# Heads of 32 rows, four scores abreast and the shift as a bias in a two-attention layer

## The chip, the cores and the metric

One core of a Trainium2 chip runs the whole layer in one program. The metric is the device time of the program in microseconds. The core has the engines PE (matmul), ACT (functions of one operand, here the exps), DVE and POOL (elementwise work) and SP, which here issues most of the transfers. Each engine works through its own list of instructions in order and waits on semaphores; transfers run on DMA engines, 16 for the core.

## The reference

2048 rows of 128 numbers go through a causal attention and then through a block with a second, full attention and a mixture of experts. Both attentions have 16 heads of 8.

```python
# attention 1: q, k rotated by position, causal, output projection, residual, layernorm
scores = q @ k.T / sqrt(8); masked above the diagonal
x = layernorm(x + softmax(scores) @ v @ Wo)
# block: attention 2 on layernorm(x), full
y = x + softmax(q2 @ k2.T / sqrt(8)) @ v2 @ Wproj
# experts: each row takes the one expert that its gate chooses (argmax of 8)
out = y + gelu(layernorm(y) @ W1[e]) @ W2[e]
```

## The kernel before, in words

**Tiles and steps.** The 16 heads are worked in four groups (G) of four (HG). Queries come in four blocks of 512 (NB, BLK), keys in 16 tiles of 128. A step is one key tile for one group and one query block: PE makes four score matmuls (keys by queries, 128x512 each, the operand pair key_rows and query_rows), ACT takes the exp of two heads at a time (two instructions of 128x1024, L862), and PE multiplies the exps by the values, 16 matmuls of 128x256. The scores of the next steps are issued ahead of the values of this one. Attention 1 is causal and has 4, 8, 12 and 16 steps a group for its four query blocks; on the diagonal the tiles are narrower (768, 512 or 256 columns an exp) and POOL masks them. Attention 2 has 16 steps for every group and block. There are 832 exps in all.

**Rows of a head.** q and k are each split in a high and a low part (NP = 2), and a head's score is the sum over all four products of parts: 4 x 8 = 32 rows of contraction. A 33rd row holds the shift of the softmax for each query, against a row of ones in key_rows. Two heads lie at partitions 0 and 64, so two score matmuls run side by side, then the next two. To come into this layout, the split parts go from SBUF to a scratch in memory (to_scratch, L312, 512 KB) and are read back: key_rows (L321) as four DMAs into 16 partitions each, query_rows (L329) as eight DMAs into 8 partitions each. The parts have two slots, so the third block's parts wait until the first block's writes have gone. The shift row of a query block is computed on DVE (row bounds from norms, a low estimate from subsampled scores, a check and, where the check fails, an exact path), and goes into query_rows by a small DMA (shift_row, L339).

**Orders.** SP issues the transfers in program order: first the inputs, then the small weights that later parts need (semaphore ld_e: output projection, second projections, gate, norms), then for each block of attention 1 the writes and reads of rows, and so on. PE, DVE and POOL have side work (projections for attention 2, expert matmuls, norms), which is put at hand-written step positions within the attention loops. Projections of attention 2 for blocks 0 to 2 are made during attention 1. Those of the last block can only be made when attention 1 has ended: between the attentions the last block's sums go through normalization, output projection, layernorm, the second projections, the bounds, and the way through memory before attention 2 begins. During attention 2's blocks 1 to 3, PE also runs the experts (six rounds per block, ACT does one tanh each, L876).

Of the kernel before, what the change touches and what calls it, by code (L numbers as in the profile page):

```python
# [42 lines left out]
KR = ROWS + 1  # L43
HALF = 64
PAIRS = H // 2
# [4 lines left out]
HG = H // G  # L50
SCALE = float(1.0 / np.sqrt(DK))
VW = DK + 1
NSUB = 64
LEAD = 4

UNDER = 64.0 / SCALE
SPAN = 124.0 / SCALE


# [9 lines left out]
SHIFT_AT = {1: (None, 5, 6, 8, 9), 2: (None, 17, 21, 23, 25)}  # L71
LOWS_AT = tuple(range(4, 12))
SIDE1_AT = {
# [3 lines left out]
}  # L77
KDMA, QDMA = 16 * 2 * NP, 16 * 2 * NP * NP


def steps_of(causal, qb):

    return TB * (qb + 1) if causal else S // P

# [14 lines left out]
def general_group(causal, qb):  # L99

    return G - 2 if causal and qb == 0 else G - 1


def first_step(causal, qb):
    return sum(G * steps_of(causal, b) for b in range(qb))


def build(nc, xT_d, x_d, wa_d, wo_d, wqkv_d, wproj_d, ln1w_d, ln1b_d, ln2w_d, ln2b_d, gw_d, gb_d,
          w1_d, w2_d, cos_d, sin_d, ident_d, blk_d, cmask_d, iota_d, kc_d, out_d):
    ctx = ExitStack()  # L110
    with ctx:
# [6 lines left out]

        KA = sb("key_rows", [P, PAIRS * S], F32R)
        QA = sb("query_rows", [P, 2 * PAIRS * BLK], F32R)  # L120
        QS = sb("query_rows_apart", [P, 2, P], F32R)

        parts = sb("parts", [P, 4 * NP * BLK])
        q3 = parts[:, 0:2 * NP * BLK].rearrange("p (s j t) -> p s j t", s=2, j=NP)
        k3 = parts[:, 2 * NP * BLK:].rearrange("p (s j t) -> p s j t", s=2, j=NP)
        W1 = parts
        V = sb("values", [P, (S // P) * H * VW])
        Pr = sb("probs", [P, 2, HG, BLK])
# [5 lines left out]
        v2 = early[:, 0:S].rearrange("p (k h d) -> p k h d", k=S // P, h=H)  # L134
# [11 lines left out]
        accs, attT = qr, kr  # L146

# [10 lines left out]
        stage = sb("expert_stage", [P, 7, HID])  # L158
# [7 lines left out]
        def slots(t):  # L166
# [7 lines left out]
        cmask = sb("cmask", [P, P])  # L174
        masked = sb("masked", [P, P])
# [5 lines left out]
        mnat = sb("row_max", [P, TB, H])  # L181
        mpart = sb("row_max_parts", [P, 2])
        nq = sb("q_norms", [P, S // P, H])
        low = sb("row_low", [P, S // P, H])
        bound = sb("row_bound", [P, S // P, H])
        shf = sb("row_shift", [P, S // P, H])

        sw = [r.rearrange("p (k h) -> p k h", h=H) for r in (
            zb[:, 0:2, :].rearrange("p i d -> p (i d)"), zb[:, 2:4, :].rearrange("p i d -> p (i d)"), hT[:, 0:2 * D])]
        kmx = sb("k_norm_max", [H, 2])  # L190
        kdg = sb("k_norm_diag", [H, H])
        kmb = sb("k_norm_rows", [P, H])
        oks = sb("row_ok", [P, 2])
        negc = sb("neg_shift", [H, S], BF16)
        negf = sb("neg_shift_final", [H, BLK])
# [11 lines left out]
        kc = bound.rearrange("p k h -> p (k h)")  # L207
# [3 lines left out]
        before = masked  # L211
        wide, small = (t.rearrange("p k h -> p (k h)") for t in (nq, low))
# [4 lines left out]
        ints = shf.rearrange("p k h -> p (k h)").bitcast(I32)  # L217
# [4 lines left out]
        k_scratch = nc.dram_tensor("k_scratch", (2, NP, DK, H, S), F32, kind="Internal").ap()  # L222
        q_scratch = nc.dram_tensor("q_scratch", (2, NP, DK, H, S), F32, kind="Internal").ap()

        ps = ctx.enter_context(nc.psum_tensor("ps", [P, 8, BLK], F32))

        sums, ps6, ps7 = ps[:, 6, :], ps[:, 6, :], ps[:, 7, :]
        ps7r = ps7.rearrange("p (i d) -> p i d", i=TB)  # L230


        ld_a, ld_w, ld_x, ld_e = (sem(n) for n in ("ld_a", "ld_w", "ld_x", "ld_e"))
        ld_b = [sem(f"ld_b{b}") for b in range(NB)]
        ld_m, ld_k, z_clear = sem("ld_m"), sem("ld_k"), sem("z_clear")
        init, ones_set, rows_set = sem("init"), sem("ones_set"), sem("rows_set")
        dch, pch = sem("dve_chain"), sem("pool_chain")
        A = {}
        for a in (1, 2):
            s = {}  # L240
            for n in ("q_proj", "k_proj", "v_proj", "q_taken", "k_taken", "v_taken", "q_split", "k_split",
                      "sq_q", "sq_k", "nk_mm", "nk_max", "kdiag", "kmb_mm", "nq_mm", "nq_taken",
                      "shift", "shiftT", "negc", "ok", "ok_mm", "flag", "final",
                      "S", "exp", "pv", "evac", "recip", "pt", "norm", "post_t", "post_e", "post_p",
                      "post_x"):
                s[n] = sem(f"a{a}_{n}")
            for n in ("gen_s", "gen_f", "gen_d"):
                s[n] = [sem(f"a{a}_{n}{b}") for b in range(NB)]


            for n in ("k_rows", "q_rows", "parts_out"):
                s[n] = [sem(f"a{a}_{n}{b}") for b in range(2)]
            s["c_row"] = sem(f"a{a}_c_row")
            A[a] = s
        dg_seen = sem("dg_seen")
        A[1]["dg"] = sem("a1_cut")
        for n in ("k_sum", "q_sum", "q_cut"):
            A[1][n] = sem(f"a1_{n}")
        k_early = sem("k_rows_early")
        z, zT, hTs, kbd, low_mm, low_taken, v_moved = (  # L260
            sem(n) for n in ("a2_z", "a2_zT", "a2_hT", "k_blockdiag_set", "low_mm", "low_taken", "v_moved"))
# [16 lines left out]
        KAv = KA[:, :].rearrange("p (h t) -> p h t", h=PAIRS)  # L278
        QAv = QA[:, :].rearrange("p (s h t) -> p s h t", s=2, h=PAIRS)
        kaf, qaf = KAv.bitcast(F32), QAv.bitcast(F32)  # L280
        Vv = V[:, :].rearrange("p (k h w) -> p k h w", h=H, w=VW)

        def rounded(p3, b):

            return p3[:, b % 2, 0, :].bitcast(F32R)
# [5 lines left out]
        def _(sp):  # L291
# [10 lines left out]
            sp.wait_ge(ones_set, 1)  # L302
            for t, s in ((cmask, cmask_d), (wo, wo_d), (wqkv, wqkv_d), (wproj, wproj_d), (gw, gw_d),
                         (iota, iota_d), (gb, gb_d)):
                sp.dma_start(t[:, :], s).then_inc(ld_e, 16)
            for n, s in enumerate((ln1w_d, ln1b_d, ln2w_d, ln2b_d)):
                sp.dma_start(ln[:, n:n + 1], s).then_inc(ld_e, 16)
            sp.dma_start(xn[:, :, :], x_d.rearrange("(t p) d -> p t d", p=P)).then_inc(ld_x, 16)

            def to_scratch(a, p3, scratch, b):  # L310

                sp.dma_start(scratch[a - 1, :, :, :, b * BLK:(b + 1) * BLK].rearrange("j d h t -> (d h) j t"),  # L312
                             p3[:, b % 2]).then_inc(A[a]["parts_out"][b % 2], 16)
# [9 lines left out]
            def query_rows(a, b):  # L323
                src = q_scratch[a - 1, :, :, :, b * BLK:(b + 1) * BLK].rearrange("j d (p two) t -> two j d p t", two=2)
                for half in range(2):
                    for i in range(NP):
                        for j in range(NP):
                            r = half * HALF + (i * NP + j) * DK
                            sp.dma_start(qaf[r:r + DK, b % 2, :, :], src[half, i]).then_inc(A[a]["q_rows"][b % 2], 16)  # L329
# [1218 lines left out]
```

## Time and profile before

| | us |
|---|---|
| runs of the kernel | 1042.5, 1058.0, 1059.2 |
| median | 1058.0 |
| the profiled execution, its own time | 1042.2 |
| its span in the profile | 1040.4 |
| PE busy | 886.2 (85%) |
| ACT busy | 797.4 (77%) |
| DVE busy | 367.8 (35%) |
| POOL busy | 230.9 (22%) |

The profile is that of one execution. The page gives, for each engine, the time it was busy, and for each group of instructions its line, operation and tiles, its number, the busy time with the mean of one in ns, and the idle time of the engine just before them with what ended it. The timeline gives single instructions (or runs of like ones, as x32) with their start and duration. Windows give each engine's busy time in a stretch.

### The profile page before, as it was taken

How to read it: one execution, taken by the hardware profiler on the slowest of the kernel's cores; microseconds unless marked ns; L12 is line 12 of the kernel's file. 1: busy time of each engine (PE TensorE's matmuls, PEld its weight loads, DVE VectorE, ACT ScalarE, POOL GpSimd, SP SyncE). 2: the span in 40 equal slices, each digit the busy share in tenths (PEclk: the TensorE clock that was granted, in tenths of full speed). 3: DMA queues.
4: the chain of work that ended last, by engine and by line, in shares of the span. 5: the costliest groups of instructions: out<-in, count | busy, mean ns of one | idle time of the engine just before them, and what ended most of it. 6: DMA issues, size and time to landing. Idle time of an engine off the chain costs nothing.

```text
span 1040.4 us, 24426 instructions
## 1 busy us (share of the span) xinstructions
PE 886.2 (85%) x9822; PEld 394.6 (38%) x9822; DVE 367.8 (35%) x1022; ACT 797.4 (77%) x908; POOL 230.9 (22%) x361
## 2 busy tenths in 40 slices
PE   5586999999998954999999999999999999993261
PEld 2242444344443422343334444444444444442031
DVE  5551453421431034320005233254332453334562
ACT  7164789799998932899999988989889898981330
POOL 6341212111100111000001233114232132331243
PEclk9787999999999976999999999999999999997565
DMA  8795013010025225900020000211000010000101
GB/s 248 152 136 122 2 42 44 1 42 3 2 67 77 32 31 93 178 22 2 3 40 14 17 2 3 39 30 37 2 3 17 12 37 3 2 11 16 36 1 36
DMA packets 30258, 43.03 MB, mean 41 GB/s; under 512 B 3904, under 2 KB 14656, under 8 KB 30144
## 3 DMA queue, kind: packets, MB, share of 16 engines
q1 hardware_dynamic: 28576, 37.75, 18.3%
q0 software_dynamic: 1536, 3.67, 1.2%
q8 instruction: 79, 1.29, 0.5%
q14 instruction: 35, 0.29, 0.1%
q10 hardware_dynamic: 32, 0.03, 0.0%
HBM read 28.73 MB, written 12.45 MB: 40 GB/s over the span
## 4 chain that ended last, share of the span: by engine, by line
PE 71%; DVE 9%; DMA 7%; ACT 5%; issue 4%; SPq 2%; POOL 1%; POOLq 0%; ACTq 0%; DVEq 0%
PE ps L437 66%; DMA k_scratch<-parts 4%; ACT probs L862 4%; PE ps L442 3%; PE ps L694 2%; DMA query_rows<-neg_shift_final 1%; SPq L329 1%; ACT squares_blockdiag L876 1%; SPq L321 1%; DVE ln_stats L1079 1%; DVE squares_blockdiag L1371 1%; DVE ln_newton L1072 1%; DVE ln_newton L1074 1%; DVE ln_newton L1073 1%; POOL z_rows L1012 0%
## 5 line engine op out<-in xcount | busy, mean ns | idle before, releaser
L862 ACT ACTIVATE probs<-ps 128x1024 f32<-128x1024 f32 (+3 forms) x832 | 742.8, 1005 | 109.8 <-PE ps L437 107.1
L437 PE MATMUL ps<-probs,values 128*9 128x256 f32 (+1 forms) x6528 | 432.0, 378 | 2.1 <-issue 1.0
L437 PE MATMUL ps<-query_rows,key_rows 33*128 33x512 f32 (+3 forms) x1664 | 330.0, 459 | 28.7 <-DMA query_rows<-neg_shift_final 14.5
L437 PEld LDWEIGHTS ps<-probs,values 128*9 128x9 f32 x6528 | 144.2, 90 | 214.2 <-issue 111.1
L437 PEld LDWEIGHTS ps<-query_rows,key_rows 33*128 33x128 f32 x1664 | 139.8, 188 | 213.3 <-ACT probs L862 116.5
L972 POOL TENSOR_SCALAR_AFFINE_SELECT probs<-probs 128x256 f32<-128x256 f32 x128 | 53.3, 417 | 265.6 <-ACT probs L862 263.5
L1005 POOL COPY expert_stage<-early_late 128x512 f32 x72 | 45.3, 665 | 163.5 <-PE ps L437 163.5
L1227 DVE COPY q_rotated<-ps 128x512 f32<-128x512 f32 x32 | 22.1, 690 | 153.5 <-PE ps L437 153.4
L986 POOL DMA_INDIRECT z_sorted<-z_rows,row_shift x16 | 15.8, 990 | 228.8 <-issue 168.9
L1001 POOL COPY expert_stage<-parts 128x512 f32 x72 | 47.9, 707 | 44.7 <-PE ps L437 39.1
L937 ACT ACTIVATE expert_stage<-parts 128x512 f32 x24 | 15.1, 630 | 49.8 <-DVE row_shift L1366 27.5
L1317 DVE TENSOR_REDUCE row_low<-ps 128x8 f32<-128x512 f32 x32 | 22.1, 691 | 75.1 <-PE ps L437 75.1
L1234 DVE RECIPROCAL recip<-ps 128x16 f32<-128x16 f32 x32 | 8.2, 257 | 90.3 <-PE ps L442 90.3
L1398 DVE COPY k_work<-ps 128x512 f32<-128x512 f32 x24 | 16.5, 689 | 63.6 <-PE ps L694 63.6
L437 PE MATMUL ps<-expert_stage,k_work 128*32 128x128 f32 x576 | 29.3, 301 | 4.1 <-issue 2.3
L437 PEld LDWEIGHTS ps<-expert_stage,k_work 128*32 128x32 f32 x576 | 24.3, 122 | 14.1 <-issue 7.6
L437 PE MATMUL ps<-early_late,w_attn 128*128 128x512 f32 x32 | 20.4, 795 | 10.4 <-DMA early_late<-in_sin 7.0
L437 PE MATMUL ps<-early_late,k_work 128*32 128x128 f32 x192 | 29.0, 301 | 0.0
L442 PE MATMUL ps<-ident,z_rows 128*128 128x128 f32 x32 | 6.5, 336 | 26.4 <-DVE z_rows L1263 13.5
L437 PE MATMUL ps<-expert_stage,h_cols 128*32 128x512 f32 x128 | 20.2, 709 | 4.4 <-ACT expert_stage L937 3.3
L894 ACT ACTIVATE parts<-k_work 128x512 fp32r<-128x512 f32 x4 | 2.5, 630 | 26.8 <-POOL k_work L955 22.4
L437 PEld LDWEIGHTS ps<-early_late,k_work 128*32 128x32 f32 x192 | 22.6, 122 | 0.0
(168 smaller groups left out, 630.0 us busy)
## 6 DMA issues: line engine op xcount, KB each, us to landing
query_rows<-q_scratch SPq DMA_DIRECT2D x64, 128.0 KB
key_rows<-k_scratch SPq DMA_DIRECT2D x20, 256.0 KB, 7.7
q_scratch<-parts SPq DMA_DIRECT2D x8, 512.0 KB, 3.5
k_scratch<-parts SPq DMA_DIRECT2D x8, 512.0 KB, 3.7
key_rows<-k_scratch SPq DMA_DIRECT2D x16, 192.0 KB, 6.8
parts<-in_w SPq DMA_DIRECT2D x1, 2048.0 KB, 18.3
early_late<-in_w SPq DMA_DIRECT2D x8, 256.0 KB, 5.9
early_late<-z_sorted SPq DMA_DIRECT2D x4, 384.0 KB, 3.1
```

The source lines that it names most:

```text
L437: return nc.tensor.matmul(out, l, r, start=start, stop=stop, skip_group_check=True)
L442: last = nc.tensor.transpose(out[0:m, i * P:(i + 1) * P], rows(i), ident[:, :])
L694: last = nc.tensor.transpose(ps[:, side_bank(b, k), c * P:(c + 1) * P], xg[r % 2][:, c * P:(c + 1) * P], ident[:, :])
L862: nc.scalar.activation(Pr[:, i % 2, 2 * p:2 * p + 2, lo:BLK], score_banks(t, p)[:, :, lo:BLK], ACT.Exp, scale=SCALE).then_inc(s["exp"], 1)
L937: nc.scalar.activation(w1s[g], W1[:, bass.ds(e * HID, HID)], ACT.Copy).then_inc(m_w1, 1)
L972: nc.gpsimd.affine_select(out=at, in_=at, compare_op=ALU.is_ge, fill=0.0, base=0, pattern=[[0, 2], [1, P]], channel_multiplier=-1).then_in ...
L986: nc.gpsimd.indirect_dma_start(out=z_sorted, out_offset=bass.IndirectOffsetOnAxis(ap=dest[:, i:i + 1], axis=0), in_=zb[:, i, :], in_offset ...
L1001: nc.gpsimd.tensor_copy(w1s[g], W1[:, bass.ds(e * HID, HID)]).then_inc(m_w1, 1)
L1005: nc.gpsimd.tensor_copy(w2s[g], W2[:, bass.ds(e * HID, HID)]).then_inc(m_w2, 1)
L1227: copy(accs[:, :], sums).then_inc(s["evac"], 1)
L1317: mark(nc.vector.tensor_reduce(low[:, t, hs], ps7.rearrange("p (h t) -> p h t", t=NSUB), AX.X, ALU.max), low_taken, 2 * b * TB + n + 1)
L1398: mark(copy(hTs2[:, :], side), m_taken, n)
```

## The change

What it does:

- The contraction of a head is exactly 32 rows. Four heads lie at partitions 0, 32, 64 and 96, and a step's four score matmuls are issued side by side. All four wait until the last exp of two steps earlier is done (before, the first two waited for an exp one earlier).
- The shift is no row any more but the bias operand of ACT's exp, one number per head pair and block of bounds, from norms of keys and queries. A check flags where this bound doesn't do, and then PE, ACT and DVE branch to an exact path (general). The rows of ones, the shift rows and their casts are gone; the low estimate subsamples 32 instead of 64 (NSUB).
- A part is written to scratch twice, so that scratch holds all 32 rows of a head, and rows are read back by one DMA for all 128 partitions (rows_in): 1 MB for a block of keys or queries of all groups.
- The parts have four slots, and nothing waits for their writes. Attention 2 has a values tile of its own.
- SP's order changes: the writes and reads of rows for attention 1's blocks come right behind the inputs, and the loads of ld_e behind them. DVE waits for ld_e ahead of the attention loop.
- Attention 2's first query block runs groups 0 and 1 over key tiles 0 to 11 first, keeps the sums (sums_so_far), then does tiles 12 to 15 of both, then groups 2 and 3. The preparation of the last block stands at step positions in this query block (PREP_AT[3]). The early key rows (k_early, 768 KB a group) are read during attention 1, the late ones (k_late, 1 MB) when the last block's keys are written.

```diff
-KR = ROWS + 1
-HALF = 64
+OLD = (NB - 1) * TB
+            if a == 2 and qb == 0:
+                spans = [(0, 0, OLD), (1, 0, OLD), (0, OLD, T), (1, OLD, T), (2, 0, T), (3, 0, T)]
...
+            def keys_out(a, b):
+                sp.wait_ge(A[a]["k_split"], b + 1)
+                for i in range(NP):
+                    sp.dma_start(k_scratch[a - 1, i, :, :, :, b * BLK:(b + 1) * BLK].rearrange("j d h t -> (d h) j t"),
+                                 k3[:, b]).then_inc(k_out[b], 16)
...
+            def rows_in(dst, scratch, a, g0, g1, t0, t1):
+                src = scratch[a - 1].rearrange("i j d (g f) t -> f (i j d) g t", f=HG)
+                return sp.dma_start(dst, src[:, :, g0:g1, t0:t1])
+            def first_key_rows(b):
+                sp.wait_ge(k_out[b], 32)
+                rows_in(kaf[:, :, b * BLK:(b + 1) * BLK], k_scratch, 1, 0, G, b * BLK, (b + 1) * BLK).then_inc(k_rows[b], 16)
+            def query_rows(a, b):
+                sp.wait_ge(q_out[b], 32 * a)
+                rows_in(qaf[:, b % 2], q_scratch, a, 0, G, b * BLK, (b + 1) * BLK).then_inc(q_rows[b % 2], 16)
+            keys_out(1, 0)
+            queries_out(1, 0)
+            first_key_rows(0)
+            query_rows(1, 0)
+            keys_out(1, 1)
+            queries_out(1, 1)
+            first_key_rows(1)
+            query_rows(1, 1)
+            keys_out(1, 2)
+            first_key_rows(2)
+            keys_out(1, 3)
+            first_key_rows(3)
+            queries_out(1, 2)
+            queries_out(1, 3)
+            for t, s in ((wo, wo_d), (wqkv, wqkv_d), (wproj, wproj_d), (gw, gw_d), (iota, iota_d), (gb, gb_d)):
                 sp.dma_start(t[:, :], s).then_inc(ld_e, 16)
...
-            def key_rows(a, pairs, t0, t1, done):
-                src = k_scratch[a - 1].rearrange("j d (p two) t -> two (j d) p t", two=2)
-                for half in range(2):
-                    for i in range(NP):
-                        r = half * HALF + i * NP * DK
-                        sp.dma_start(kaf[r:r + NP * DK, pairs, t0:t1], src[half, :, pairs, t0:t1]).then_inc(done, 16)
...
+            rows_in(kaf[:, :, OLD * P:S], k_scratch, 2, 0, G, OLD * P, S).then_inc(k_late, 16)
+            queries_out(2, NB - 1)
...
+            dve.wait_ge(ld_e, 16 * 10)
```

## Rows read from the trace of the kernel before

**Rows 1.** Page: busy time of each engine; the costliest group.

```profile
PE 886.2 (85%) x9822; PEld 394.6 (38%) x9822; DVE 367.8 (35%) x1022; ACT 797.4 (77%) x908; POOL 230.9 (22%) x361
...
L862 ACT ACTIVATE probs<-ps 128x1024 f32<-128x1024 f32 (+3 forms) x832 | 742.8, 1005 | 109.8 <-PE ps L437 107.1
```

**Rows 2.** Timeline of ACT, attention 2: start us, us, what [idle before].

```profile
479.76 29.44 ACT L862 ACTIVATE probs<-ps 128x1024 f32<-128x1024 f32 x32 [0.26 <-PE ps L437]
509.46 29.44 ACT L862 ACTIVATE probs<-ps 128x1024 f32<-128x1024 f32 x32 [0.26 <-PE ps L437]
```

**Rows 3.** Timeline of PE, attention 2, where PE is behind.

```profile
709.68 0.73 PE L437 MATMUL ps<-query_rows,key_rows 33*128 33x512 f32 x4
...
710.35 1.05 PE L437 MATMUL ps<-probs,values 128*9 128x256 f32 x16
...
711.33 0.73 PE L437 MATMUL ps<-query_rows,key_rows 33*128 33x512 f32 x4
```

**Rows 4.** Timeline of ACT: tanh rows of the experts.

```profile
592.57 0.65 ACT L876 ACTIVATE squares_blockdiag<-squares_blockdiag 128x512 f32<-128x512 f32 x1
...
619.00 0.63 ACT L876 ACTIVATE squares_blockdiag<-squares_blockdiag 128x512 f32<-128x512 f32 x1
...
631.86 0.63 ACT L876 ACTIVATE squares_blockdiag<-squares_blockdiag 128x512 f32<-128x512 f32 x1
...
727.61 0.65 ACT L876 ACTIVATE squares_blockdiag<-squares_blockdiag 128x512 f32<-128x512 f32 x1
```

**Rows 5.** Timeline of ACT: where blocks and their last groups begin and end.

```profile
57.52 3.35 ACT L862 ACTIVATE probs<-ps 128x1024 f32<-128x1024 f32 x4 [2.67 <-PE ps L437]
...
95.95 1.96 ACT L862 ACTIVATE probs<-ps 128x1024 f32<-128x1024 f32 x2 [10.45 <-PE ps L437]
...
146.65 3.77 ACT L862 ACTIVATE probs<-ps 128x1024 f32<-128x1024 f32 x4 [0.64 <-PE ps L437]
...
161.25 3.77 ACT L862 ACTIVATE probs<-ps 128x1024 f32<-128x1024 f32 x4 [0.32 <-PE ps L437]
...
230.89 3.77 ACT L862 ACTIVATE probs<-ps 128x1024 f32<-128x1024 f32 x4 [0.32 <-PE ps L437]
...
252.00 3.77 ACT L862 ACTIVATE probs<-ps 128x1024 f32<-128x1024 f32 x4 [0.32 <-PE ps L437]
...
346.30 3.77 ACT L862 ACTIVATE probs<-ps 128x1024 f32<-128x1024 f32 x4 [0.32 <-PE ps L437]
...
373.68 0.38 ACT L862 ACTIVATE probs<-ps 128x256 f32<-128x256 f32 x1 [0.22 <-PE ps L437]
...
412.58 3.77 ACT L862 ACTIVATE probs<-ps 128x1024 f32<-128x1024 f32 x4 [14.16 <-PE ps L437]
...
539.16 11.32 ACT L862 ACTIVATE probs<-ps 128x1024 f32<-128x1024 f32 x12 [0.26 <-PE ps L437]
```

**Rows 6.** The chain that ended last, at the start: start us, us, what.

```profile
21.19 3.73 DMA k_scratch<-parts
24.93 0.68 SPq L321
...
33.68 18.22 DMA k_scratch<-parts
```

**Rows 7.** Windows: from:to, us, busy of five engines, PEclk, DMA share, GB/s.

```profile
22.50:24.50 2.00, 0.00 (x0) 0.00 (x0) 2.00 (x4) 0.00 (x0) 0.65 (x1) 0.72 0.97 370
28.00:33.00 5.00, 1.02 (x4) 0.38 (x4) 4.48 (x17) 0.01 (x1) 0.87 (x1) 0.50 1.08 136
38.00:47.00 9.00, 6.87 (x28) 3.44 (x27) 4.64 (x9) 2.27 (x5) 4.10 (x3) 0.86 0.54 76
...
161.75:162.20 0.45, 0.45 (x6) 0.19 (x2) 0.00 (x0) 0.45 (x2) 0.00 (x0) 1.00 0.49 187
```

**Rows 8.** Timeline of DVE between the attentions: largest key norm, flag.

```profile
397.08 0.68 DVE L1118 TENSOR_REDUCE k_norm_max<-ps 16x1 f32<-16x512 f32 x1 [0.16 <-PE ps L437]
...
406.50 0.15 DVE L1172 CAST flags<-ps 1x1 int32<-1x1 f32 x1 [0.44 <-PE ps L437]
```

More of the change, by code:

```diff
@@ L42 @@
 ROWS = NP * NP * DK
-KR = ROWS + 1
-HALF = 64
-PAIRS = H // 2
 BLK = 512
@@ L96, with general_tiles @@
 OPS = len(IN_SHADE)
[L99 to L105, printed above, removed]
+def general_tiles(a, qb):
+    banks = qb + 1 if a == 1 else NB
+    return banks, sum(b + 1 if a == 1 else NB for b in range(qb))
 def build(nc, xT_d, x_d, wa_d, wo_d, wqkv_d, wproj_d, ln1w_d, ln1b_d, ln2w_d, ln2b_d, gw_d, gb_d,
@@ L323, in query_rows @@
[L323 to L329, printed above, removed]
+            sp.dma_start(cmask, cmask_d).then_inc(ld_c, 16)
@@ L590, in scores @@
-            def scores(s, slot, g, kt_at, t, lo, p):
-                if 2 * t + p:
-                    pe.wait_ge(s["exp"], 2 * t + p)
-                for hh in range(2):
-                    rows = slice(hh * HALF, hh * HALF + KR)
-                    pair = g * HG // 2 + p
-                    last = mm(score_banks(t, p)[:, hh, lo:BLK], KAv[rows, pair, kt_at:kt_at + P], QAv[rows, slot, pair, lo:BLK])
-                last.then_inc(s["S"], 1)
-            def values(a, step, p):
-                s, n = A[a], step["n"]
-                t, i, lo = step["t"], step["i"], step["lo"] // P
-                pe.wait_ge(s["exp"], 2 * t + p + 3)
+                turn_taken()
@@ new lines, in scores @@
+            def scores(step):
+                r, t = step["r"], step["t"]
+                for p in range(2):
+                    if 2 * t + p:
+                        pe.wait_ge(exp, 2 * t + p)
+                    if p == 0 and t:
+                        pe.wait_ge(exp, 2 * t + 1)
+                    for hh in range(2):
+                        rows = slice((2 * p + hh) * ROWS, (2 * p + hh + 1) * ROWS)
+                        last = mm(score_banks(t, p)[:, hh, step["lo"]:BLK],
+                                  KAv[rows, r["g"], step["kt"] * P:(step["kt"] + 1) * P],
+                                  QAv[rows, r["qb"] % 2, r["g"], step["lo"]:BLK])
+                    last.then_inc(S_set, 1)
@@ L606, in values @@
+            def values(step, p):
+                r, t, lo = step["r"], step["t"], step["lo"] // P
+                vals = Vv if r["a"] == 1 else V2v
+                pe.wait_ge(exp, 2 * t + p + 3)
                 if step["cut"] is not None:
[L607 to L609 removed]
+                    pe.wait_ge(cut_done, step["cut"] + p)
+                if step["start"] and p == 0 and r["n"]:
+                    pe.wait_ge(evac_done, r["n"])
@@ new lines, in attention @@
+            def attention(a, qb):
+                shift = 2 * (a - 1) + (qb > 0)
+                if qb < 2:
+                    act.wait_ge(bias_set, shift + 1)
+                for r in runs_in(a, qb):
+                    for n in range(r["k1"] - r["k0"]):
+                        exps(run_step(r, n), shift)
+                        if n == TURN_STEP and r["last"]:
+                            general(a, qb)
+                        if a == 2 and qb and r["at"] + n in TANH_AT:
+                            tanh(qb - 1, TANH_AT[r["at"] + n])
@@ L1476, in _ @@
             rotate1(1)
-            settle(1)
-            general(1, 0)
+            bound(1, 0, 1)
+            shift(0, 0)
             for b in range(1, NB):
```

1133 lines of the change are left out of this document (528 added, 605 removed), and 7 rows, old and new, of tables (PREP_AT, SIDE1_AT).

## The prediction, made before the changed kernel was timed

> **What bounds the kernel now.** I read the page first. PE is busy 85% of the span, ACT 77%; ACT waits 109.8 us in front of its 832 exps, nearly all of it for PE's scores [rows 1]. These are averages over stages, so the timelines come next, stage by stage.
>
> In a stretch of attention 2 where PE has nothing but attention, 32 exps of 128x1024 run without a gap: 29.44 us, or 0.92 us each, and a group of 16 key tiles takes 509.46 − 479.76 = 29.70 us [rows 2]. There ACT is the bound: 1.84 us a step of two exps. Where PE is behind (it has side work), one step of PE takes 711.33 − 709.68 = 1.65 us: 0.67 for the four scores up to the start of the values, 0.98 for the values [rows 3]. So PE has 0.2 us of slack a step, and whatever side work exceeds that is paid by the span.
>
> In a query block of attention 2 with experts, the period is 727.61 − 592.57 = 135.0 us against 4 × 29.70 = 118.8 on ACT alone, and an expert round of six steps (six rounds to a block) is 631.86 − 619.00 = 12.86 us, which is 6 × 1.65 and some 3.0 us of expert matmuls [rows 3, 4]. Here PE bounds.
>
> Attention 1's block 0 runs from 57.52 to 85.50; blocks 1 to 3 begin at 95.95, 161.25 and 252.00 and end at 374.06; their last groups, free of side work, take 14.60, 21.11 and 27.76 us [rows 5]. Ahead of block 1 ACT stands idle for 10.45 us. Between the attentions it has no exp from 374.06 to 412.58: 38.5 us of output projection, norms, projections, bounds and the way through memory, all in series [rows 5]. Behind attention 2 comes a tail of some 100 us that the change doesn't touch.
>
> At the start the chain of waits is SP's queue and DMA: the first key write takes 3.73 us to land, key rows are issued at 24.93, query rows after them, and the next key write is waited for 18.22 us from 33.68 on, because it sits behind the slow reads of rows in the same queues [rows 6]. The windows say how slow [rows 7]: writes run at 370 GB/s with all engines busy (share 0.97), reads into 16 partitions at 136 GB/s with a share of 1.08, reads into 8 partitions at 76 GB/s with a share of only 0.54.
>
> **The change, part by part.** The execution profiled took 1042.2 us (span 1040.4); the median of the three runs is 1058.0, 1.5% more. My sum starts from 1042.2.
>
> *Scores four abreast.* Four matmuls of 512 columns now run side by side instead of two and two. The 0.67 us for two pairs loses one pair's stream, 512 columns at 2.4 GHz = 0.21 us (the granted clock, 1.00 in a busy window of attention [rows 7], is the upper of its two levels). PE's step goes from 1.65 to about 1.44 us. All four wait for the last exp of two steps ago, so in the stretches bound by ACT the look-ahead shrinks; but 1.84 − 1.44 = 0.4 us of slack covers that, and I count nothing for it. If that cover is missing, a step costs up to 0.2 us more.
>
> *Attention 1, blocks 1 to 3.* Floors on ACT are four times the pure groups: 58.4, 84.4 and 111.0 us, against 65.3, 90.75 and 122.1 measured [rows 5]. PE's need is now 32, 48 and 64 steps less 0.21 us each, 6.7, 10.1 and 13.4 us less, so 58.6, 80.7 and 108.7: near or under the floor. Gain: 6.7 + 6.4 + 11.0 = **24 us**.
>
> *Between the attentions.* Attention 2 begins on key tiles 0 to 11, whose rows are ready, and the last block's projections move into its first query block. The 38.5 us go. **Gain 38.5.**
>
> *Attention 2.* Query block 0 takes 539.16 − 412.58 = 126.6 us now, 7.8 over the floor [rows 5]; it gets the last block's preparation as new side work, so I count 4 us. Blocks 1 to 3: 64 × 0.21 = 13.4 us less PE work at most, to 121.6. Steps with no side work give nothing back (ACT bounds them); the six expert rounds go from 12.86 to 6 × 1.44 + 3.0 = 11.6 us, 7.5 in all. I take 8 for each: 23 us with rounding down. **Gains together: 24 + 38.5 + 4 + 23 ≈ 90 us.**
>
> *Shift as bias.* The shift rows, the casts for them and the memsets of ones go. The memsets lay beside the first loads and projections, so I count nothing for them. Between the attentions DVE needs 9.4 us from the keys' largest norm (397.08) to the flag (406.50) [rows 8]. The new bound is made of fewer operations, on one number per head; I price it at 4 us where it is waited for (between nothing and those 9.4) and at nothing later: DVE is 35% busy [rows 1]. The general path is skipped at the price of a branch. A bias operand of ACT's exp is not in the trace as such; I count nothing, and 0.1 us on each of 832 exps would be 83 us: the groups would show it at once.
>
> *Rows through memory, the part that costs.* A part is now written twice: 1 MB for keys and 1 MB for queries of a block, 2.8 us per MB at 370 GB/s [rows 7]. Rows are read by one DMA for all 128 partitions, 1 MB a block, whose outermost source dimension is the head within the group: 4. Before, reads with an outer dimension of 16 filled all 16 engines (1.08) and reads with 8 filled half (0.54) [rows 7]. By that pattern, 4 fill a quarter. Per engine the rate is between 76/8 = 9.4 GB/s, the long reads into 8 partitions, and 187/8 = 23.4, the first 0.45 us of such a read, equal to the writes' 370/16 = 23.1 [rows 7]. So one read of 1 MB takes r = 10.7 to 28 us on 4 engines. The new reads touch one partition of each quarter at a time, which neither row shows; I take the geometric middle, 15 GB/s per engine, **r = 17**.
>
> The pattern in the rows is also a rule of the Trainium skill, "DMA: Bandwidth & Descriptors", section "Why a DMA increments its semaphore by 16 and not by 1": a DMA uses the largest number of engines up to 16 that divides the slowest dimension of both its access patterns. For 4 and 128 it gives 4 engines, and speaks against this change; were it not so here, the sum below would come out at the third rival's 953 to 985 us. The rows at 8 and 16 agree with it; none shows 4.
>
> *What the slow reads hold up.* SP's order is new: the loads of ld_e (output weights, second projections, gate, norms) are issued last, behind four key writes, four query writes, key rows 0 to 3 and query rows 0 and 1. That is six reads of r on the same queues. DVE waits for ld_e ahead of its attention loop, so behind that wait stand the bounds of block 1, which PE needs at its second step, and with PE all of attention 1 stops. Key rows 0 can start at about 26 us (24.93 before [rows 6], one more write). Then ld_e lands at 26 + 6r + 17 (6 MB of writes by 2.8) + 8 (four waits of SP for a write to land: 3.73 us for half a MB [rows 6], of which 1.4 is the moving, so some 2 us each) = 51 + 6r: **153 us for r = 17**. Behind it come 4 us of bounds and the 25 us that remain of block 0 (28.0 us in all [rows 5], the first step and a half done), so block 1's first exp is at 81 + 6r instead of 95.95: −15 + 6r, which is +87 at r = 17.
>
> *A second wait.* The late key rows are needed 24 steps, 44 us, into attention 2. In front of them stand an early read (0.75 r), a query read (r), the writing of the last keys and themselves. Before, the last keys were split 23 us after attention 1's end (397.08 − 374.06 [rows 5, 8]); beside other work I take 30. Two writes and their landing make 4.7, the landing of the read 2: 30 + 6.7 + r − 44 = 10 us at r = 17, 5 at 13, 26 at 23 (there 1.75 r = 40 is later than 30), 40 at 28, nothing under 8.
>
> **The sum.** 1042.2 − 90 − 15 + 6r + stall = 937 + 6r + stall. r = 17 gives 937 + 102 + 10 = 1049, say **1050 us**. At r = 13 it is 1020, at 23 1101, at 10.7 1003, at 28 1144.
>
> **Rivals.**
> *One: the reads keep the slow rate per engine* (r of 23 and above): 1100 to 1144, **slower**. For it: all long reads of rows in the trace, into 8 or 16 partitions, run at 8.5 to 9.4 GB/s per engine [rows 7]. Against it: their engines all write neighbouring partitions, the new ones 32 apart, and the first packets ran at 23.4. It decides from r = 20 on (the sum passes 1072).
> *Two: four engines at full rate*, r = 10.7 to 13: 1003 to 1020, faster. For it: the first packets and the writes. Against it: every long read.
> *Three: the read spreads over all engines after all*, r = 2.7 (370 GB/s) to 8 (136): 953 to 985. For it: 128 destination partitions, as in the writes. Against it: the two shares of [rows 7].
> *Four: four scores don't run abreast*, PE stays at 1.65 a step: half of attention 1's and most of attention 2's gains go, about 35 us, so 1085 at r = 17. For it: the trace shows pairs only. Against it: nothing in the step suggests why four row groups should differ from two; but the slack for a shorter look-ahead is 0.4 us.
>
> **How the numbers follow.** Four engines with r from 13 to 23: 0.45 (rival four is inside it, with 0.05). Rival one: 0.18. Rival two: 0.21. Rival three: 0.16. The likeliest has its own range of 1020 to 1100. The range 965 to 1120 leaves out the best of rival three (0.08) and the worst of rival one (0.12). What can be told from no change is about 2% here, since runs of the kernel before differ by 1.6%; taken around 1050, the middle of the runs, that is 1029 to 1071. Faster: rivals two and three and the low end of the likeliest, 0.16 + 0.21 + 0.05 = 0.42. Slower: rival one and the upper part of the likeliest, 0.18 + 0.14 = 0.32. The rest, 0.26, is within 2%. The sign hangs on r alone: it turns at about 17.
>
> **What the profile after would show.** Right: a DMA share near 0.25 and under 100 GB/s in most of the first 150 us; key-row DMAs of 15 to 20 us; ACT idle for most of 60 to 150 us, with DVE held by ld_e at its end; no gap of exps between the attentions; groups of 16 steps still at 29.7 us, expert rounds at 11.6 to 12.1; four scores in some 0.46 us. Wrong: reads that fill all 16 engines, block 1's first exp before 130 or after 220 us, groups over 30.5 us (look-ahead), or expert rounds still at 12.9.

## The result: slower, 1134.8 against 1047.2 us

The changed kernel takes 1134.84 us in the median (1131.8 to 1145.7, 10 runs), the kernel before 1047.15 (1040.2 to 1059.2, 10 runs). The ratio is 1.087, with a 95% interval of 1.082 to 1.093; it leaves out two executions of the kernel before that were over 1.5% slower than its fastest. The prediction was 1050 with a range up to 1120, so it missed on the slow side. Slower had a chance of 0.32 there; 0.18 of it was rival one's, whose mechanism is not what happened. The execution profiled took 1137.9 us.

The page of the kernel after, the lines that answer to [rows 1]:

```profile
span 1136.1 us, 24535 instructions
PE 791.5 (70%) x9748; PEld 341.8 (30%) x9748; DVE 340.1 (30%) x996; ACT 853.5 (75%) x901; POOL 223.1 (20%) x359
...
L834 ACT ACTIVATE probs<-ps,minus_shift 128x1024 f32<-128x1024 f32 (+3 forms) x832 | 815.5, 1090 | 166.4 <-PE ps L450 165.2
```

PE is 95 us less busy, as meant. But ACT's exps take 815.5 us instead of 742.8, and ACT waits 166.4 us in front of them instead of 109.8. The timeline of ACT in the kernel after shows both, and where:

```profile
51.76 3.74 ACT L834 ACTIVATE probs<-ps,minus_shift 128x1024 f32<-128x1024 f32 x4 [5.97 <-PE ps L450]
136.77 0.69 ACT L834 ACTIVATE probs<-ps,minus_shift 128x512 f32<-128x512 f32 x1 [81.27 <-PE ps L450]
...
166.86 4.27 ACT L834 ACTIVATE probs<-ps,minus_shift 128x1024 f32<-128x1024 f32 x4 [2.64 <-PE ps L450]
...
512.76 2.12 ACT L834 ACTIVATE probs<-ps,minus_shift 128x1024 f32<-128x1024 f32 x2 [6.79 <-PE ps L450]
...
534.51 32.27 ACT L834 ACTIVATE probs<-ps,minus_shift 128x1024 f32<-128x1024 f32 x32 [0.26 <-PE ps L450]
```

One stop of 81.27 us stands in block 0 of attention 1; block 1 begins at 166.86 instead of 95.95; and 32 exps without a gap take 32.27 us where they took 29.44 [rows 2]. The 38.5 us between the attentions are gone: attention 2 begins at 455.50, 0.26 us after attention 1's last exp.

Where the 95.7 us of span are, by the first exp of each block (the exps counted off in the timeline: 32, 64, 96 and 128 in attention 1, four times 128 in attention 2). The two columns on the right are experiments, told below; both have faster reads and earlier loads and leave out the shift, the last one the branch to the exact path too:

| us | before | after | repaired | and no branch |
|---|---|---|---|---|
| to the first exp | 57.5 | 51.8 | 48.9 | 49.8 |
| attention 1, block 0 up to block 1's first exp | 38.4 | 115.1 | 28.5 | 28.1 |
| block 1 | 65.3 | 67.2 | 64.7 | 61.8 |
| block 2 | 90.7 | 93.2 | 91.8 | 89.7 |
| block 3 | 122.1 | 128.3 | 116.5 | 115.7 |
| between the attentions | 38.5 | 0 | 0 | 0 |
| attention 2, block 0 | 122.2 | 144.4 | 125.9 | 121.6 |
| block 1 | 134.6 | 144.9 | 134.6 | 131.6 |
| block 2 | 135.0 | 146.6 | 139.5 | 133.5 |
| block 3 and the tail | 236.0 | 244.7 | 235.7 | 228.5 |
| span | 1040.4 | 1136.1 | 986.1 | 960.2 |

The waits put down to DMA and DVE name the large stop. The chain of waits of the kernel after, at the start (start us, us, what), and the two rows of the waits (us in total, times, longest):

```profile
44.25 11.38 DMA q_scratch<-parts
...
57.96 15.40 SPq L342
73.40 11.57 DMA k_scratch<-parts
...
89.12 16.53 DMA k_scratch<-parts
...
127.31 5.19 DMA ln_wb<-in_ln2b
```

```profile
DVE bound_work L1087 <- DMA ln_wb<-in_ln2b: 83.6, 1, 83.6
```

```profile
PE ps L450 <- DVE bound_diag L1091: 89.6, 2, 81.0
```

DVE stands 83.6 us for the last load of ld_e, which lands at 132.5; PE stands 81.0 us for the bound that is queued behind that wait on DVE. That is the stop of the prediction, at its place.

### The profile page after: what moved, and what is told of

The parts are those of the page before. It is cut to its first block, busy times and chain, and to the rows that moved or that the text cites. A ratio compares the mean times of both kernels' runs of the same rounds, so it can differ in the third digit from the quotient of the medians.

```text
span 1136.1 us, 24535 instructions
## 1 busy us (share of the span) xinstructions
PE 791.5 (70%) x9748; PEld 341.8 (30%) x9748; DVE 340.1 (30%) x996; ACT 853.5 (75%) x901; POOL 223.1 (20%) x359
## 4 chain that ended last, share of the span: by engine, by line
ACT 34%; PE 31%; issue 12%; DMA 9%; DVE 8%; SPq 4%; POOL 1%; ACTq 0%; POOLq 0%; DVEq 0%
ACT probs L834 32%; PE ps L450 28%; DMA k_scratch<-parts 3%; SPq L342 2%; DMA key_rows<-k_scratch 2%; PE ps L704 1%; DMA y_sorted<-early_late 1%; SPq L349 1%; PE ps L455 1%; DMA q_scratch<-parts 1%; DMA z_rows<-y_sorted,slot_numbers 1%; ACT squares_blockdiag L874 1%; POOL z_rows L977 1%; SPq L383 1%; DVE squares_blockdiag L1323 1%
## 5 line engine op out<-in xcount | busy, mean ns | idle before, releaser
L834 ACT ACTIVATE probs<-ps,minus_shift 128x1024 f32<-128x1024 f32 (+3 forms) x832 | 815.5, 1090 | 166.4 <-PE ps L450 165.2
L450 PE MATMUL ps<-probs,values 128*9 128x256 f32 (+1 forms) x6528 | 447.7, 388 | 2.0 <-DVE q_rotated L1183 1.6
L450 PE MATMUL ps<-query_rows,key_rows 32*128 32x512 f32 (+3 forms) x1664 | 212.6, 494 | 159.1 <-ACT probs L834 141.5
L450 PEld LDWEIGHTS ps<-query_rows,key_rows 32*128 32x128 f32 x1664 | 91.1, 188 | 327.7 <-ACT probs L834 291.8
L970 POOL COPY parts<-early_late 128x512 f32 x72 | 45.6, 671 | 179.3 <-PE ps L450 179.3
L949 POOL DMA_INDIRECT z_sorted<-z_rows,slot_numbers x16 | 15.7, 981 | 244.1 <-DVE slot_numbers L1313 240.4
L966 POOL COPY parts<-parts 128x512 f32 x72 | 48.0, 708 | 51.9 <-PE ps L450 46.7
L904 ACT ACTIVATE parts<-parts 128x512 f32 x24 | 15.1, 630 | 50.1 <-DVE slot_numbers L1318 28.2
L450 PE MATMUL ps<-parts,k_work 128*32 128x128 f32 x576 | 30.6, 310 | 9.7 <-issue 8.0
L450 PEld LDWEIGHTS ps<-parts,k_work 128*32 128x32 f32 x576 | 24.9, 124 | 19.8 <-issue 14.0
L1087 DVE TENSOR_SCALAR bound_work<-q_norm_max,k_norm_max 16x1 f32<-16x1 f32 (+1 forms) x4 | 0.8, 200 | 83.6 <-DMA ln_wb<-in_ln2b 83.6
```

The source lines that it names most:

```text
L450: return nc.tensor.matmul(out, l, r, start=start, stop=stop, skip_group_check=True)
L834: nc.scalar.activation(Pr[:, t % 2, 2 * p:2 * p + 2, lo:BLK], score_banks(t, p)[:, :, lo:BLK], ACT.Exp, bias=bias[:, shift, 2 * r["g"] + p ...
L904: nc.scalar.activation(w1s[g], W1[:, bass.ds(e * HID, HID)], ACT.Copy).then_inc(m_w1, 1)
L949: nc.gpsimd.indirect_dma_start(out=z_sorted, out_offset=bass.IndirectOffsetOnAxis(ap=dest[:, i:i + 1], axis=0), in_=zb[:, i, :], in_offset ...
L966: nc.gpsimd.tensor_copy(w1s[g], W1[:, bass.ds(e * HID, HID)]).then_inc(m_w1, 1)
L970: nc.gpsimd.tensor_copy(w2s[g], W2[:, bass.ds(e * HID, HID)]).then_inc(m_w2, 1)
```

## The experiments

Four questions: what do the slow reads cost, what makes the exps longer, where did the gain of a shorter PE step go, and does a repaired kernel beat both.

**The bias taken off the changed kernel.**

```diff
-  ACT.Exp, bias=bias[:, shift, 2 * r["g"] + p:2 * r["g"] + p + 1], scale=SCALE)
+  ACT.Exp, scale=SCALE)
```

> The changed kernel with the bias operand left off the 832 fast exps (the shift, one number per head pair, drops out of the softmax, so only the protection from overflow is left out). Theory one (the bias operand costs a fixed 0.09 us per exp, whatever its width): full exps follow each other every 0.92 us again instead of 1.005, exps of 128x256 take 0.38 instead of 0.47, and the time falls by 55 to 75 us, to about 1065. Rival (four scores abreast disturb ACT's reads of PSUM, or the shorter look-ahead shows as longer exps): exps stay near 1.0 us and the time stays within 10 us of 1135. Both: the idle of some 81 us in block 0 stays.

Measured: 1092.0 us, 43 less. That is short of the expected 55 to 75 in the time, but the exps are as theory one has them. ACT's instructions by shape, of the kernel after and then of this one (busy us, mean ns of one), and 32 exps without a gap in this one:

```profile
L834 ACT ACTIVATE probs<-ps,minus_shift 128x512 f32<-128x512 f32 x32 | 21.0, 712 | 86.4 <-PE ps L450 86.2
L834 ACT ACTIVATE probs<-ps,minus_shift 128x256 f32<-128x256 f32 x32 | 15.2, 475 | 5.5 <-PE ps L450 5.1
```

```profile
L834 ACT ACTIVATE probs<-ps 128x512 f32<-128x512 f32 x32 | 18.0, 597 | 85.9 <-PE ps L450 85.9
L834 ACT ACTIVATE probs<-ps 128x256 f32<-128x256 f32 x32 | 12.3, 384 | 7.9 <-PE ps L450 4.8
...
517.86 29.54 ACT L834 ACTIVATE probs<-ps 128x1024 f32<-128x1024 f32 x32 [0.34 <-PE ps L450]
```

A quarter-width exp loses 0.09 us, a full one too (1.008 to 0.92 in runs without a gap). The half-width ones lose 0.115 in the mean, but the shortest of them 0.09 as well (0.679 to 0.591). It is a fixed price per instruction, not one per element, so four matmuls that disturb ACT's reads are not the cause. 832 × 0.09 would be 75 us; 43 of them showed in the time. In the trace ACT is 67 us less busy with exps, and waits 23 us more in front of them.

**A bias put on the kernel before.**

```diff
+  nc.scalar.activation(zero[:, 0:1], onesf[:, 0:1], ACT.Copy, scale=0.0)
-  ACT.Exp, scale=SCALE)
+  ACT.Exp, bias=zero[:, 0:1], scale=SCALE)
```

> The kernel before with one thing added: a bias operand on its exps, a column of zeros made once at the start. Theory one: each exp becomes 0.09 us longer, groups free of side work go from 29.7 to 32.4 us, and the time rises by 40 to 70 us (less than 832 x 0.09 = 75, since blocks 1 to 3 of attention 2 are partly bound by PE), to 1090 to 1115. Rival (scores abreast are the cause): nothing changes, within 5 us of 1047.

Measured: 1087.5 us, a ratio to the kernel before of 1.031 (1.013 to 1.048). That is some 32 us, less than the 40 to 70 expected, and the time is just under the expected range. The exps are as expected. The timeline of ACT in attention 2:

```profile
469.34 32.25 ACT L864 ACTIVATE probs<-ps,zero_bias 128x1024 f32<-128x1024 f32 x32 [0.17 <-PE ps L439]
501.76 32.25 ACT L864 ACTIVATE probs<-ps,zero_bias 128x1024 f32<-128x1024 f32 x32 [0.17 <-PE ps L439]
```

32 exps in 32.25 us, as in the kernel after, with pairs of scores and the old look-ahead. The operand alone makes the exps longer, whatever stands in it.

**ld_e loaded early.**

```diff
+            for t, s in ((wo, wo_d), (wqkv, wqkv_d), ...): sp.dma_start(...).then_inc(ld_e, 16)
             keys_out(1, 0)
...
-            for t, s in ((wo, wo_d), (wqkv, wqkv_d), ...): sp.dma_start(...).then_inc(ld_e, 16)
```

> The changed kernel with the ten ld_e loads issued right behind the inputs, ahead of the first key write, everything else as it is. Theory (DVE's wait for ld_e behind the slow reads holds attention 1): the 81 us idle in block 0 goes, block 1's first exp comes at 95 to 105 us instead of 167, and the time falls by 60 to 70 us, to 1065 to 1075. Rival (the reads of rows themselves, on four engines, are late anyway): block 1's first exp comes at 130 us or later and the gain is under 35 us.

Measured: 1091.7 us, 43 less, which is neither. Block 1's first exp comes at 88.60, earlier than expected, but a new stop follows inside block 1. ACT's timeline and DVE's waits of this run:

```profile
142.74 2.12 ACT L835 ACTIVATE probs<-ps,minus_shift 128x1024 f32<-128x1024 f32 x2 [33.33 <-PE ps L451]
```

```profile
DVE x_rows L1211 <- DMA x_rows<-in_x: 38.0, 1, 38.0
```

The load of x, which the residual of block 0 needs, stood behind ld_e in the same queue and is the next to be late. So the wait for ld_e was one of two that the slow reads hold up. With both loads early and the reads faster, a later run has neither stop.

**Reads over 16 engines.**

```diff
-                return sp.dma_start(dst, src[:, :, g0:g1, t0:t1])
+                for f in range(HG):
+                    sp.dma_start(dst[f * ROWS:(f + 1) * ROWS], src[f, :, g0:g1, t0:t1]).then_inc(done, 16)
```

> The changed kernel with each read of rows cut in four transfers, one per head of a group, 32 partitions each with the 32 rows as the outermost dimension. Theory (a read uses as many of the 16 engines as its outermost dimension allows, 4 in the changed kernel): the DMA share in reads goes from about 0.25 to about 1, a read of 1 MB takes 2.7 to 8 us instead of about 11, ld_e lands 30 to 55 us earlier than at 132, and the time falls by as much, to 1080 to 1105. Rival (all 16 engines were used already, and the order of SP's waits alone makes ld_e late): less than 10 us.

Measured: 1063.5 us, 71 less, more than the theory's 30 to 55; ld_e lands at 74.5, 58 us earlier. Windows of the kernel after (stretches in which little but reads moves) and of this run (from:to, us, busy of five engines, PEclk, DMA share, GB/s):

```profile
24.00:42.00 18.00, 13.40 (x41) 6.99 (x41) 11.33 (x25) 4.49 (x9) 9.09 (x8) 0.72 0.26 77
52.00:72.00 20.00, 0.69 (x4) 0.32 (x4) 0.00 (x0) 3.50 (x4) 1.63 (x4) 0.50 0.25 74
68.00:74.00 6.00, 0.00 (x0) 0.00 (x0) 0.00 (x0) 0.00 (x0) 0.00 (x0) 0.50 0.27 90
94.00:104.00 10.00, 0.00 (x0) 0.00 (x0) 0.00 (x0) 0.00 (x0) 0.00 (x0) 0.50 0.26 76
```

```profile
22.00:26.00 4.00, 0.00 (x0) 0.00 (x0) 3.83 (x7) 2.79 (x5) 3.96 (x4) 0.62 1.01 261
```

A read with 4 as its outermost dimension shows the share of a quarter of the engines. Its rate wanders, from 62 to 109 GB/s in steps of 2 us, at about the same share; over the long stretches it is about 77, or 19 per engine if four are busy. By that, 1 MB takes 13.6 us. With 32 outermost the share is that of all engines, and at 261 GB/s 1 MB takes 4.0 us. The edit changes two things, the outermost dimension and the number of transfers in flight; that the dimension does it rests on [rows 7], where eight transfers into 8 partitions each still showed a share of 0.54. Block 1's first exp moves from 166.9 to 106.2, and 9.3 us come out of attention 2's block 0 (135.1 instead of 144.4), where the late key rows were waited for. A stop of 25.6 us is left in block 0:

```profile
78.71 0.69 ACT L835 ACTIVATE probs<-ps,minus_shift 128x512 f32<-128x512 f32 x1 [25.55 <-PE ps L451]
```

**All three, and x early too.** The edits above together, with the loads of the constants and of x behind ld_e's.

> The changed kernel with three edits: no bias operand on the fast exps (which leaves out the protection from overflow), reads of rows in four transfers of 32 partitions, and the loads of ld_e, the constants and x issued right behind the inputs. If the three causes are separate and all there is, the time is that of the changed kernel less 43 (bias, as measured alone), less 71 (reads, alone), less the 26 us of idle that the reads alone left in block 0: about 995. If something else still holds block 0, its idle stays above 5 us and the time above 1010. The gains from a shorter PE step (24 us in attention 1, 23 in attention 2) are not expected to show here, since exps without the bias alone did not bring them.

Measured: 996.1 us, as expected; block 0's largest idle is 1.2 us. Bias 43, reads 71 and the rest of the stop 26 add up.

**The look-ahead of before.**

```diff
-                    if p == 0 and t:
-                        pe.wait_ge(exp, 2 * t + 1)
```

> The same with the extra wait of the score matmuls taken out: the first pair of a step waits only for the exp that frees its own banks, as in the kernel before, and the second pair likewise. Theory (the wait of all four for the later exp leaves ACT one pair ahead at most, so each piece of side work on PE stalls it, and this ate the gain of four abreast): attention 2's blocks 1 to 3 fall from about 136 to 122 to 130 us each, attention 1's blocks by 3 to 8 each, in all 25 to 50 us, to 950 to 970. Rival (the pieces of side work, and waits behind them, are what stalls ACT, whatever the look-ahead): under 8 us.

Measured: 988.1 us, 8 less, just at the rival's bound. So the shorter look-ahead does cost, but 8 us and not 25 to 50. This is the column "repaired" of the table, and the run called the repaired kernel below; it leaves out the shift. Attention 2's blocks 1 and 3 still take what they took before the change, and block 2 takes 4.5 us more, though PE's step is shorter.

**PE's step made long again.**

```diff
-                    for hh in range(2):
+                    for hh in range(2) if p == 0 else (0, 1, 0, 1):
```

> The run without bias and with the look-ahead of before, with the second pair of score matmuls of each step issued twice, so that PE's step is again as long as with two pairs one behind the other (0.21 us more); the result of a step is the same. Theory one (PE's step bounds the blocks with side work, and what four scores abreast give back is hidden by something else that got worse): blocks 1 to 3 of attention 2 take 8 to 13 us more each, attention 1's 3 to 8, in all 30 to 55 us. Rival (these blocks are bound by ACT's exps and by stops at single pieces of side work, and 0.2 us of a PE step is nearly free): under 15 us in all, so four scores abreast are worth no more than that.

Measured: 1016.5 us, 28 more. It falls between theory one's 30 and the rival's 15, near theory one in the sum, but not in its parts: attention 2's blocks 1 to 3 take 7, 1 and 9 us more, attention 1's blocks 1 to 3 no more than 3 in all. Four scores abreast are worth up to 28 us; up to, since step 43 below became longer than in the kernel before. Then something else eats them. The time from step to step in block 1 of attention 2 shows what (us between the first exps of successive steps, steps 38 to 43, an expert round, and step 51; worked out from the timelines of ACT):

```
step   before   repaired   no branch   scores again
38      2.50     2.28       2.28        2.51
39      2.51     2.30       2.29        2.52
40      2.34     2.35       2.35        2.34
41      1.81     1.81       1.81        1.81
42      1.80     1.81       1.81        1.81
43      1.89     1.88       1.88        2.13
51      4.09     6.99       4.03        5.65
```

An expert round is not a sum on PE. Two steps of six are bound by PE (2.50, now 2.28: they give back 0.22 each), one holds the tanh, and three are bound by ACT and give nothing. A round gives 0.4 us (12.85 to 12.43) instead of the 1.3 of the prediction. And one step, 51, has become 2.9 us longer. There the branch past the exact path stands in PE's list. PE's timeline of the repaired kernel at that place, and the exp that waits:

```profile
579.00 0.51 PE L452 MATMUL ps<-query_rows,key_rows 32*128 32x512 f32 x4
579.44 1.05 PE L452 MATMUL ps<-probs,values 128*9 128x256 f32 x16
580.42 0.66 PE L457 MATMUL ps<-ident,q_rotated 128*128 128x128 f32 x4
...
584.18 0.31 PE L452 MATMUL ps<-parts,k_work 128*32 128x128 f32 x3 [3.10 <-issue]
...
586.43 1.81 PE L452 MATMUL ps<-probs,values 128*9 128x256 f32 x16
```

```profile
586.60 1.97 ACT L834 ACTIVATE probs<-ps 128x1024 f32<-128x1024 f32 x2 [5.05 <-PE ps L452]
```

**The branch taken out.** PE, ACT and DVE no longer branch to the exact path; what the check would refuse is then computed without protection.

```diff
             def general(a, qb, steps):
+                return
```

> The run without bias and with the look-ahead of before, with the branches to the exact path taken out of PE, ACT and DVE, so nothing is left for scores that the check would refuse. Theory (in each block PE stops about 3 us at the skipped branch, where ACT shows idle times of 4.8 to 8 us in attention 2 against 2.2 in the kernel before): those idle times fall to 2 us or less and the time falls by 10 to 25 us, to 963 to 978. Rival (the stop at that place is a wait for side work): under 5 us.

Measured: 965.0 us, 23 less than with the branch (two runs, 962.0 and 968.1). PE's and ACT's timelines at the same step, and ACT's of the kernel before at its step:

```profile
570.85 0.66 PE L457 MATMUL ps<-ident,q_rotated 128*128 128x128 f32 x4
572.44 0.31 PE L452 MATMUL ps<-parts,k_work 128*32 128x128 f32 x3 [0.94 <-issue]
...
573.88 1.05 PE L452 MATMUL ps<-probs,values 128*9 128x256 f32 x16
```

```profile
574.06 1.94 ACT L835 ACTIVATE probs<-ps 128x1024 f32<-128x1024 f32 x2 [2.09 <-PE ps L452]
```

```profile
644.51 1.94 ACT L862 ACTIVATE probs<-ps 128x1024 f32<-128x1024 f32 x2 [2.15 <-PE ps L437]
```

The stop falls from 3.10 to 0.94 us, ACT's idle time there from 5.05 to 2.09, as in the kernel before (2.15). Between the two profiled executions lie 25.9 us. Some 19 of them stand in the six blocks whose stop at the branch is over 2 us, so this much is the branch's; 2.9 stand in block 1 of attention 1, which has no such stop, and 4.6 in the tail. The edit takes the branches of ACT and DVE out as well; PE's stop is the one that shows.

The kernel before has a branch too, and no such stop. Why was not tried, but the traces show what happens in the stop: instructions are loaded, 16 KB at a time, on a queue of their own (q8). The rows of that queue (packets, MB, share): of the repaired kernel from 577 to 590, around the stop; of the stop alone, 581.1 to 584.1; and of the kernel without the branch from 567 to 580, around the same place:

```profile
q8 instruction: 4, 0.07, 2.2%
q8 instruction: 1, 0.02, 1.9%
q8 instruction: 2, 0.03, 1.1%
```

In the repaired kernel seven of the eight blocks have a stop of 1.6 us or more at the branch, and in each of the seven such a load starts 2.4 to 2.7 us before PE goes on. The eighth block has neither. Without the branch no load falls in the 0.94 us that are left in each of attention 2's blocks 1 to 3. So PE seems to wait for the code behind the exact path that it jumps over. That the kernel before escapes this because it jumps over less code is a guess.

The stop also costs clock. Windows behind it, of the repaired kernel and of the one without the branch (PEclk, the granted clock, is third from the end):

```profile
584.00:588.00 4.00, 3.82 (x52) 1.90 (x52) 0.29 (x1) 1.41 (x2) 2.06 (x4) 0.58 0.02 4
572.00:576.00 4.00, 3.56 (x64) 1.97 (x68) 0.63 (x3) 1.94 (x3) 2.28 (x4) 1.00 0.00 0
```

After PE's stop the granted clock of the repaired kernel is at its lower level, 0.50, from 584.6 to 588.0, and the 16 matmuls with the values take 1.81 us instead of 1.05. It falls like this at the stop in all four blocks of attention 2, for 3.4 to 6.8 us, and at none of these places in the kernel without the branch.

**The repaired kernel with the bias.**

> The kernel with reads in four transfers, early loads and the look-ahead of before, but the bias operand kept, so all of the changed kernel's computation. By the bias alone (43 us in the changed kernel, 37 added to the kernel before) it should stand 35 to 60 us above the run with the look-ahead and no bias: 995 to 1025. Up to 72 us (832 x 0.087) if PE no longer hides any of it.

Measured: 1036.5 us, a ratio of 0.990 (0.976 to 1.004): all of the changed kernel's computation, and no clear difference from the kernel before. It stands 48 us above the run without the bias, between the 43 alone and 75 and within the 35 to 60 expected. The expected 995 to 1025 counted on a faster run without the bias.

**No shift at all, with a check.** The flag is set when the bound on any score is over 72.5 after scaling.

```diff
-                link(ts(wide, wide, -BELOW, None, ALU.is_ge))
...
+                link(ts(mid[:, 0:2, :], ub[:, 0:2, :], SLACK, None, ALU.is_le))
+                link(nc.vector.tensor_reduce(oks[:, 2:4], mid[:, 0:2, :], AX.X, ALU.min))
```

> A version meant to be used: reads in four transfers, early loads, the look-ahead of before, no shift at all on the fast exps, and the flag that leads to the exact path set whenever the bound on any score is over 72.5 after scaling (so the fast path can't overflow). It should agree with the run without bias and with the look-ahead within 5 us, as the check works off the path.

Measured: 6475.8 us. The expectation was wrong: the exact path ran. Its rows, among the instructions on sums_so_far (durations min/median/max ns, first and last start us):

```profile
L857 ACT ACTIVATE sums_so_far<-ps,row_max x1024: 687/687/688, 461.8 to 6341.2; 128x512 f32<-128x512 f32 x171
```

All 1024 of its exps lie in attention 2 (from 353.9 us on), and each of its blocks takes some 1,370 us longer; attention 1 took its usual times, without the exact path. In attention 2 the bound on a score is over 72.5, so by this check it needs a shift. Attention 1 doesn't, which leads to the last run.

**The shift in attention 2 alone.** As the repaired kernel with the bias, but attention 1's exps have none, and attention 1's flag is the check just told; nothing is left out.

```diff
+  away = dict(bias=bias[:, shift, ...]) if r["a"] == 2 else {}
-  ACT.Exp, bias=bias[:, shift, ...], scale=SCALE)
+  ACT.Exp, scale=SCALE, **away)
```

> A version with nothing left out: reads in four transfers, early loads, the look-ahead of before, the bias operand kept in attention 2 and left off in attention 1, where the flag for the exact path is now set whenever the bound on any score is over 72.5 after scaling. Attention 1's blocks should take what they took in the run without bias (28.5, 64.7, 91.8, 116.5 us instead of 32.6, 65.3, 97.9, 125.5 with it), so 20 us less than the run with the bias everywhere: 1010 to 1022, faster than the kernel before by 2 to 4%. If exps of attention 1 are not what bounds those blocks, it stays at 1030 or more.

Measured: 1016.9 us (1010.9 to 1025.0, 6 runs), a ratio to the kernel before of 0.975 (0.968 to 0.983). It is faster than both kernels, than the one before by 1.7 to 3.2%. Attention 1's blocks take 28.6, 60.0, 92.7 and 118.2 us, close to what was expected. ACT's full exps by kind:

```profile
L835 ACT ACTIVATE probs<-ps,minus_shift 128x1024 f32<-128x1024 f32 x512 | 522.7, 1147 | 34.7 <-PE ps L452 33.5
L835 ACT ACTIVATE probs<-ps 128x1024 f32<-128x1024 f32 x224 | 210.2, 1048 | 30.1 <-PE ps L452 29.9
```

## Why the prediction was wrong, point by point

**Reads of rows: the engines right, the rate better than the point, on the lucky side.** The reads show the share of a quarter of the engines, as argued from the shares at 8 and 16 [rows 7]. But at 77 GB/s each of four engines ran at 19, not at 15: r = 13.6 instead of 17, which is near the lower end of the likeliest range and just above rival two's. Six reads make that 20 us of luck. The geometric middle had no reason behind it; why the rate of these reads wanders between 62 and 109 GB/s is open.

**What the reads hold up: right.** DVE's wait for ld_e, the bound behind it, PE behind the bound: all as told. With r = 13.6 the formula lands ld_e at 133; it landed at 132.5. Block 1's first exp came at 166.9 against 163 by the formula, 4 us later. The agreement is partly luck, since a term in it is not what the rows show: 8 us were counted for four waits of SP, and the chain above has waits of 11.38, 11.57 and 16.53 us and an issue held for 15.40 us. The reads move on during these waits.

**Shift as bias: the wrong step.** "I count nothing" stood beside the right multiplication, 0.1 us on each of 832 exps. It is 0.09 us, and 43 us of the time, the largest term that the sum lacks. As a bound it belonged in the range; nothing in the trace excluded it, since no exp there had a bias operand. With it as an upper end the range would have held the result. The sign of being wrong "groups over 30.5 us" came true (32 exps take 32.27 us), but by the bias and not by the look-ahead that it names.

**The skipped branch: priced at nothing, 23 us.** The cover was said to be that it is skipped. It stands in PE's list in each of eight blocks, seven of which show a stop there; at step 51 of attention 2's block 1 it makes 2.9 us, by the stop and by the lower clock behind it. Some 19 of the 23 us stand where these stops are.

**The shorter look-ahead: priced at nothing, 8 us.**

**Four scores abreast: the step right, its gain overstated.** In the repaired kernel the values follow the scores after 0.44 us (579.00 to 579.44 above) instead of 0.67. The prediction took blocks as sums over PE and expected 24 + 4 + 23 us. Without branch, bias and late reads the blocks gave 10.9 in attention 1, 0.7 in block 0 of attention 2 and 12.1 behind it: 27 short. Of the 12.1, 4.7 lie in the tail behind the last exp, which no part of the change explains. Only the steps that PE bounds give back 0.22 us, two of six in an expert round. (I also read [rows 5] at 539.16 as the start of block 1; by the count of exps it begins at 534.83, so block 0 was only 3.4 us above its floor.)

**Between the attentions: right.** 38.5 us, gone.

**The late key rows: right in kind.** Block 0 of attention 2 stops for 6.79 us at its 25th step, where PE waits for them:

```profile
511.86 0.80 PE L450 MATMUL ps<-query_rows,key_rows 32*128 32x512 f32 x4 [7.27 <-DMA key_rows<-k_scratch]
```

With faster reads 9.3 us go, against 6 by the formula at r = 13.6.

**The sum again.** At r = 13.6 it says 937 + 82 + 6 = 1025; the profiled execution took 1137.9, or 113 more. The terms above, each measured in its own run, make 4 (block 1's first exp) + 3 (late keys, beyond the 6) + 43 (bias) + 23 (branch) + 8 (look-ahead) + 27 (gain not there) = 108, and 5 stay open. They were taken from kernels that differ in more than one thing, so an agreement this close is partly luck; that nothing large is left is not. The steps that failed are thus the three terms put at nothing, the bias first, and the gain counted as sums over PE.

Rival one gave 1100 to 1144, where the time lies, but by reads at 9.4 GB/s per engine. These didn't occur: the slowest 2 us had 62 GB/s, or 15.5 per engine. Rival four didn't either.

## What to carry to other kernels

An operand that an instruction didn't have before is an unknown price on every instance: where ACT is the bound, bound it by count, or move it off that instruction. When SP's order changes, list for every load that moved back who waits for it first; mending one such wait brings out the next. And a gain on PE is worth what the steps bound by PE are in number, counted step by step, not what PE's sum over a stage suggests.

## What the runs showed of the hardware

- A bias operand adds 0.09 us to an exp, whatever its width: 0.384 to 0.475 us for 256 columns in the mean, 0.591 to 0.679 for the shortest of 512, 0.92 to 1.008 for 1024 in a run without gaps; a column of zeros costs the same.
- A read of 128 partitions whose source has 4 as the outermost dimension showed a DMA share of 0.25 to 0.27 and 74 to 90 GB/s; cut in four reads of 32 partitions each it showed 1.01 and 261 GB/s.
- A skipped branch in PE's list stopped PE for 3.10 us where 0.94 us remained without it; a load of 16 KB of instructions falls in the stop, and behind it the granted clock was at its lower level for 3.4 us.
